# An attention loop: one ring of transposed Q, pass-one matmuls in pairs per key tile, and denominators inverted in four partition groups

### What does this kernel compute?

```python
def reference(x, W_attn, W_out, b_out, ffn...):
    xn = layernorm(x)
    q, k, v = split(xn @ W_attn)                     # (2, 16, 1024, 16), (2, 4, 1024, 16), (2, 4, 1024, 64)
    q, k = rope(q), rope(k)
    scores = einsum('bkgqd,bkld->bkgql', q.reshape(2, 4, 4, 1024, 16), k) / 16 ** 0.5
    probs = softmax(scores)                          # over 1024 keys
    ctx = einsum('bkgql,bkle->bkgqe', probs, v)
    attn = merge_heads(ctx) @ W_out + b_out
    return x + attn + moe_ffn(xn, ffn...)            # top 2 of 8 experts, plus the base network
```

### What was edited?

`T2` is gone. The transposed Q tiles form one ring of four in `QTs`, which both passes read; the negated maxima go to a small DRAM tensor (`md`) and from there by two transfers into one row of the ring's tile for each head (`send_max`). The pass-one matmuls come as one pair of heads in every key tile, right after the scores, and each of the two `ps_f` tiles now holds both heads of one half of the keys. `DEN` makes sixteen matmuls of 256 columns into four groups of 32 partitions instead of eight of 512 columns into two groups of 64. `invert` transposes half as many columns and takes the reciprocals of 128 x 8 values; eight transfers of 32 partitions x 8 values then copy them between the partition groups (`send_rden`), and VectorE spreads them in PSUM (`spread`) after the reduce of key tile 6. `K0` and `K1` move from slot 0 to 1, `T1` from 1 to 2; `DEN` stays in 3. The first pass-one work, which stands in the last steps of the expert network, begins two steps later (`TAIL`).

The diff, cut by declarations of semaphores and a few start values:

```diff
@@ -29,7 +29,7 @@
 ROWS = NF * P
 RING = 4
 LATE = 4
-TAIL = 16
+TAIL = 14
 ST = 64
 MCOL = 48
 PAIRS = NH // 2
@@ -72,6 +72,7 @@
         qd = nc.dram_tensor("qd", ((GROUPS + 1) * 2 * L, P), F32, kind="Internal").ap()
         kd = nc.dram_tensor("kd", ((GROUPS // 2 + 1) * L, 2 * ST), F32, kind="Internal").ap()
         vd = nc.dram_tensor("vd", ((GROUPS // 2 + 1) * L, 2 * DV), F32, kind="Internal").ap()
+        md = nc.dram_tensor("md", (2, 2 * QT, P), F32, kind="Internal").ap()
         cd = nc.dram_tensor("cd", ((UNITS + 1) * P, QH), F32, kind="Internal").ap()
...
@@ -151,7 +150,9 @@
         table = sb("table", [P, 1])
         rstd = sb("rstd", [P, NT])
         mpart = sb("mpart", [P, 2, QT * 2 * 2])
+        negm = sb("negm", [P, 2, 2, QT])
         den_t = xT[:, :, :].rearrange("p r c -> p (r c)")
+        rden_own = sb("rden_own", [P, QH // 64])
         rden_t = sb("rden_t", [P, QH // 32])
         lg = sb("lg", [P, NT, E])
...
@@ -228,13 +232,13 @@
-        PRO = [(-3, "T1"), (-3, "K0"), (-3, "K1"), (-2, "T1"), (-1, "T1"), (-1, "T2")]
-
-        SLOT = {"K0": 0, "K1": 0, "T1": 1, "DEN": 3, "T2": 5}
+        PRO = [(-3, "T1"), (-3, "K0"), (-3, "K1"), (-2, "T1"), (-1, "T1")]
+
+        SLOT = {"K0": 1, "K1": 1, "T1": 2, "DEN": 3}
         BODY = []
         for lu in range(8):
             k = {0: ["K0"], 1: ["K1"]}.get(lu % 4, [])
-            BODY += [(lu, n) for n in sorted(["T1", "T2", "DEN"] + k, key=lambda n: SLOT[n])]
+            BODY += [(lu, n) for n in sorted(["T1", "DEN"] + k, key=lambda n: SLOT[n])]
         def misc_index(it, lu, name):
@@ -248,7 +252,7 @@
                 return {-2: 4, -1: 5}[lu]
             if lu == 0:
                 return it * len(BODY) + len(PRO)
-            return misc_index(it, lu - 1, "T2") + 1
+            return misc_index(it, lu - 1, "T1") + 1
         def misc_of(lu, slot):
             return [n for l, n in BODY if l == lu and SLOT[n] == slot]
@@ -377,10 +381,35 @@
             load_x(NF - 1, (NF - 1) % 2)
             sp.wait_ge(t_misc, 3)
             load_k(0, 1)
+
+            def send_max(it, lu):
+
+                v = lu + 2
+                sp.wait_ge(t_negm, at(it, v, 1, 1))
+                sp.dma_start(md[v % 2].rearrange("c p -> p c"), negm[:, v % 2, :, :].rearrange("p e t -> p (e t)"),
+                             allow_slow_non_contiguous=True).then_inc(t_ms[v % 2], 16)
+                sp.wait_ge(t_ms[v % 2], 16 * (v // 2 + 1) if it is None else it * 64 + 16 * (v // 2 + 1))
+                for e in range(2):
+                    row = e * ST + MCOL
+                    sp.dma_start(QTs[row:row + 1, v % 4, :].bitcast(F32),
+                                 md[v % 2, e * QT:(e + 1) * QT, :].rearrange("(o t) p -> o (t p)", o=1)).then_inc(t_mx[v % 2], 16)
+
+            def send_rden(it, lu):
+
+                sp.wait_ge(t_rd, at(it, lu, 1, 1))
+                sp.wait_ge(t_rb, at(it, lu, 1, 1))
+                for e in range(2):
+                    for half in range(2):
+                        for r in range(2):
+                            src, dst = 32 * (2 * e + half), 32 * (2 * e + r)
+                            sp.dma_start(rden_t[dst:dst + 32, 8 * half:8 * half + 8], rden_own[src:src + 32, :]).then_inc(t_rx, 16)
+
+            send_max(None, -2)
             for n in (NF - 4, NF - 3, NF - 2, NF - 1):
                 store_y(n, n % 2)
             for h in range(2):
                 sp.wait_ge(f_ys[h], YS_ALL[h])
+            send_max(None, -1)
             sp.dma_start(wo, w_out.rearrange("(c p) d -> p c d", p=P)).then_inc(o_w, 16)
             with sp.Fori(0, UNITS // 8) as it:
                 for lu in range(8):
@@ -393,6 +422,8 @@
                     if lu % 4 == 2:
                         sp.wait_ge(t_misc, misc_index(it, lu - 1, "K1") + 1)
                         load_k(it, lu // 4 + 2)
+                    send_rden(it, lu)
+                    send_max(it, lu)
                     sp.wait_ge(t_nrm, at(it, lu, 1, 3))
                     sp.dma_start(cd[ds(at(it, lu, 1) * P, P), :], ctx_nrm[:, lu % 2, :]).then_inc(t_cst[lu % 2], 16)
...
@@ -428,6 +461,8 @@
                     load_ctx(t)
                 if t >= 2:
                     load_rows(t - 2)
+                if t == LATE + 1:
+                    send_rden(None, UNITS)
         @block.gpsimd
...
@@ -667,9 +703,7 @@
                 act.wait_ge(t_misc, misc_index(it, lu, name) + 1)
                 if name == "T1":
-                    dst = QT1[:, (lu + 3) % 2, :]
-                elif name == "T2":
-                    dst = QT2[:, (lu + 1) % 2, :]
+                    dst = QTs[:, (lu + 3) % 4, :]
                 else:
                     g2 = 0 if lu < 0 else (lu // 4 + 1) % 2
                     k = int(name[1])
@@ -941,11 +975,12 @@
                     ev_y(n - 1, (n0 + h - 1) % 2)
-            def reduce(it, lu, qt, e):
-
-                dve.wait_ge(t_p1, at(it, lu + 2, 16, 4 * qt + 3 + e))
-                V.tensor_reduce(mpart[:, lu % 2, 4 * qt + 2 * e:4 * qt + 2 * e + 2],
-                                ps_f[e][:, :].rearrange("p (c k) -> p c k", c=2), AX.X, ALU.max).then_inc(t_red, 2)
+            def reduce(it, lu, kt):
+
+                dve.wait_ge(t_p1, at(it, lu + 2, 16, 2 * kt + 2))
+                qt, kc = kt // 2, kt % 2
+                V.tensor_reduce(mpart[:, lu % 2, 4 * qt:4 * qt + 4].rearrange("p (e k) -> p e k", k=2)[:, :, kc],
+                                ps_f[kc][:, :].rearrange("p (e k) -> p e k", e=2), AX.X, ALU.max).then_inc(t_red, 2)
             def reduce_one(lu, j):
@@ -954,23 +989,28 @@
             def negmax(it, lu):
                 dve.wait_ge(t_red, at(it, lu + 2, 16, 16))
-                V.tensor_reduce(q_nat[:, (lu + 2) % 4, :, :].rearrange("p t (e c) -> p t e c", e=2)[:, :, :, MCOL].bitcast(F32R),
+                if it is not None:
+                    dve.wait_ge(t_mx[lu % 2], it * 128 + 32 * (lu // 2 + 1))
+                V.tensor_reduce(negm[:, lu % 2, :, :].rearrange("p e t -> p t e").bitcast(F32R),
                                 mpart[:, lu % 2, :].rearrange("p (t e k) -> p t e k", e=2, k=2),
                                 AX.X, ALU.max, negate=True).then_inc(t_negm, 1)
             def invert(it, lu):
                 dve.wait_ge(t_misc, misc_index(it, lu, "DEN") + 1)
-                V.transpose(den_t, ps_misc).then_inc(t_dt, 1)
+                V.transpose(den_t[:, 0:QH // 2], ps_misc[:, 0:QH // 2]).then_inc(t_dt, 1)
                 dve.wait_ge(t_dt, at(it, lu, 1, 1))
-                V.reciprocal(rden_t[:, :], den_t[:, ::32]).then_inc(t_rd, 1)
-                dve.wait_ge(t_rd, at(it, lu, 1, 1))
+                V.reciprocal(rden_own[:, :], den_t[:, 0:QH // 2:32]).then_inc(t_rd, 1)
+
+            def spread(it, lu):
+
+                dve.wait_ge(t_rx, at(it, lu, 128, 128))
                 V.transpose(ps_misc.rearrange("p (b j) -> p b j", j=32),
                             rden_t[:, :].unsqueeze(2).to_broadcast([P, QH // 32, 32])).then_inc(t_rb, 1)
             def normalise(it, lu):
-                dve.wait_ge(t_rb, at(it, lu, 1, 1))
+                dve.wait_ge(t_rb, at(it, lu, 1, 2))
                 dve.wait_ge(t_cev, at(it, lu, 1, 1))
                 dve.wait_ge(t_cst[lu % 2], 16 * (lu // 2) + 16 if it is None else it * 64 + (16 * (lu // 2) + 16))
                 V.tensor_tensor(ctx_nrm[:, lu % 2, :], ctx_raw[:, lu % 2, :], ps_misc, ALU.mult).then_inc(t_nrm, 1)
@@ -1002,15 +1042,14 @@
             dve.wait_ge(t_set, 3)
             with dve.Fori(0, UNITS // 8) as it:
                 for lu in range(8):
-                    for qt in range(2):
-                        reduce(it, lu, qt, 0)
-                        reduce(it, lu, qt, 1)
-                    invert(it, lu)
+                    for kt in range(8):
+                        reduce(it, lu, kt)
+                        if kt == 4:
+                            invert(it, lu)
+                        if kt == 6:
+                            spread(it, lu)
+                    negmax(it, lu)
                     normalise(it, lu)
-                    for qt in range(2, 4):
-                        reduce(it, lu, qt, 0)
-                        reduce(it, lu, qt, 1)
-                    negmax(it, lu)
             f = [0]
@@ -1031,6 +1070,8 @@
                 h = t % 2
                 if t == LATE:
                     invert(None, UNITS)
+                if t == LATE + 1:
+                    spread(None, UNITS)
                     normalise(None, UNITS)
                 dve.wait_ge(o_in[h], 32 * (t // 2 + 1))
                 olink(V.tensor_tensor(fa[:, h, :], fx[:, h, :], fy[:, h, :], ALU.add))
@@ -1201,17 +1242,15 @@
                     pe.wait_ge(t_q[v % 4], cnt)
                     for j in range(QT):
                         last = tr(ps_misc[:, j * P:(j + 1) * P], q_nat[:, v % 4, j, :], ident)
-                elif name == "T2":
-                    v = lu + 1
-                    pe.wait_ge(t_negm, at(it, v, 1, 1))
```

(43 more changed lines are left out.)

### What does the profiler show before the change?

The page is one execution under the profiler, slowest core; times in us unless marked ns, Lnnn a source line. Parts: engine busy times, 40 slices in busy tenths (PEclk is TensorE's granted clock), DMA queues, the critical chain, the costliest instruction groups (busy, mean ns, idle before and its releaser), DMA issues.

```text
span 1057.8 us, 17367 instructions
## 1 busy us (share of the span) xinstructions
PE 952.7 (90%) x4894; PEld 526.4 (50%) x4895; DVE 700.5 (66%) x986; ACT 454.9 (43%) x650; POOL 672.0 (64%) x372
## 2 busy tenths in 40 slices
PE   4775697999989999999999999999999999998776
PEld 3554586778877777333333333333333333332666
DVE  5848764455536665576766676766767676777887
ACT  2541122222223222556555565656565555655221
POOL 2539168134530001688988898989889898988643
PEclk9988899899989999999999999999999999999888
DMA  6898435133351112321203110222112221114665
GB/s 213 227 270 287 150 130 184 55 109 109 121 155 43 40 41 55 90 71 36 70 27 100 45 60 30 64 87 58 49 35 69 76 64 30 60 46 118 184 189 155
DMA packets 140912, 105.82 MB, mean 100 GB/s; under 512 B 36672, under 2 KB 130880, under 8 KB 140352
## 3 DMA queue, kind: packets, MB, share of 16 engines
q1 hardware_dynamic: 124768, 75.52, 24.6%
q10 hardware_dynamic: 11360, 15.08, 4.2%
q0 software_dynamic: 4736, 14.68, 4.2%
HBM read 57.28 MB, written 41.94 MB: 94 GB/s over the span
## 4 chain that ended last, share of the span: by engine, by line
PE 66%; DVE 10%; issue 7%; DMA 7%; POOL 4%; ACT 3%; SPq 2%; ACTq 0%; POOLq 0%; DVEq 0%
PE ps L1256 21%; PE ps_s L1248 8%; PE ps_f L1239 8%; PE ps L1133 7%; PE ps_f L1112 6%; PE ps L1213 5%; POOL xd L486 3%; ACT big L704 3%; PE ps_s L1112 3%; DMA wrk<-yd 2%; PE ps L1208 2%; PE ps L1203 2%; DMA xt_in<-xd 2%; DMA kd<-wrk 2%; PE ps_f L1119 2%
## 5 line engine op out<-in xcount | busy, mean ns | idle before, releaser
L947 DVE TENSOR_REDUCE mpart<-ps_f 128x2 f32<-128x1024 f32 x256 | 301.8, 1219 | 143.0 <-PE ps_f L1239 121.6
L704 ACT ACTIVATE big<-ps_s 128x1024 f32<-128x1024 f32 x256 | 262.2, 1024 | 188.5 <-PE ps_s L1248 188.3
L529 POOL TENSOR_TENSOR big<-big 128x1024 f32<-128x1024 f32 x128 | 299.1, 2376 | 0.6
L1256 PE MATMUL ps<-big,mid 128*64 128x512 f32 x1032 | 278.3, 618 | 0.8 <-DVE wrk L813 0.6
L539 POOL TENSOR_TENSOR big<-big 128x1024 f32<-128x1024 f32 x64 | 151.2, 2363 | 64.0 <-ACT big L704 64.0
L1248 PE MATMUL ps_s<-QT_r,KT_r 64*128 64x512 f32 x512 | 117.2, 449 | 8.1 <-ACT big L704 8.1
L1239 PE MATMUL ps_f<-KT_r,QT_r 64*128 64x512 f32 x512 | 95.8, 445 | 2.9 <-DVE mpart L947 2.9
L1239 PEld LDWEIGHTS ps_f<-KT_r,QT_r 64*128 64x128 f32 x512 | 39.1, 184 | 107.7 <-DVE mpart L947 69.5
L1256 PEld LDWEIGHTS ps<-big,mid 128*64 128x64 f32 x1032 | 51.0, 134 | 77.6 <-issue 75.8
L1248 PEld LDWEIGHTS ps_s<-QT_r,KT_r 64*128 64x128 f32 x512 | 49.0, 184 | 80.3 <-issue 75.5
L1112 PE MATMUL ps_f<-big_r,xT_hi 128*128 x232 | 76.8, 412 | 0.0
(11 more groups left out here) (161 smaller groups left out, 1426.8 us busy)
## 6 DMA issues: line engine op xcount, KB each, us to landing
mid<-qd SPq DMA_DIRECT2D x36, 256.0 KB, 2.9
cd<-big SPq DMA_DIRECT2D x33, 256.0 KB, 2.1
qd<-wrk SPq DMA_DIRECT2D x16, 512.0 KB, 3.3
big<-cd SPq DMA_DIRECT2D x16, 512.0 KB, 5.7
yd<-wrk SPq DMA_DIRECT2D x55, 128.0 KB, 1.7
mid<-kd SPq DMA_DIRECT2D x20, 256.0 KB, 4.0
xt_in<-xd SPq DMA_DIRECT2D x39, 128.0 KB, 2.1
big<-L_ffn_expert_gate_up ACTq DMA_DIRECT2D x4, 1024.0 KB, 8.6
```

The lines of the kernel that those rows point to most:

```text
L529: nc.gpsimd.tensor_tensor(o, o, probs[:, kt, :, :], ALU.add).then_inc(t_add, 1)
L704: nc.scalar.activation(probs[:, kt, :, :], ps_s[:, :].rearrange("p (h q) -> p h q", h=2), ACT.Exp, scale=SCALE).then_inc(t_e, 1)
L947: V.tensor_reduce(mpart[:, lu % 2, 4 * qt + 2 * e:4 * qt + 2 * e + 2], ps_f[e][:, :].rearrange("p (c k) -> p c k", c=2), AX.X, ALU.max).th ...
L1256: last = mm(ps_ctx[e * DV:(e + 1) * DV, :], v_nat[:, g2, kt, :], probs[:, kt, e, :], start=start, stop=stop)
```

### How long did it take before?

| | |
|---|---|
| time, median of 3 runs | 1060.66 us (1059.94 to 1063.91) |
| profiled execution | 1059.72 us |
| its span | 1057.8 us |
| PE (TensorE matmul) | 952.7 us busy, 90% |
| DVE (VectorE) | 700.5 us busy, 66% |
| POOL (GpSimd) | 672.0 us busy, 64% |
| ACT (ScalarE) | 454.9 us busy, 43% |
| DMA | mean 100 GB/s |

### What was predicted before the run?

A loop through VectorE and SyncE, about 16.7 us with K transposes, not TensorE's sum of about 15.8, was to set the unit. That kept 0.7 of 1.6 us a unit, 23 us in all: 1036 us, 8 in 10 between 1010 and 1065.

### Faster or slower?

The kernel now needs 17.5% more time.

The changed kernel takes 1246.7 us, the median of 4 runs (1243.79 to 1252.72), against 1061.22 us of the kernel before in the same runs: a ratio of 1.1751, with a 95% interval of 1.1699 to 1.1804. It is 17.5% slower.

The account below looks back on a forecast made before the run.

Parts of the forecast that it names:

- Removing the second transpose and spreading pass one: On TensorE's path: dropping Q's second transpose saves 0.59 us a unit, filling waits for the exponential perhaps 0.2 us.
- The denominators' matmuls: On TensorE's path: four partition groups side by side halve the denominators' 1.72 us a unit, saving 0.86 us.
- The unit before: Attention loop before the change: 17.42 us from one denominator step to the next, nearly all matmuls, 32 units.
- The eight transfers: Between the reciprocal and its spreading: 0.38 us an issue and 2.1 us to landing, about 5.1 us.
- The rest of VectorE's ring: From the transfers' landing to the next reciprocal: spreading, reduces, normalising, first key tiles and denominators, about 11.4 us.
- The maxima's path through DRAM has a unit of slack, but shares SyncE's order: Maxima stored to DRAM and loaded back: a unit of slack, SyncE's order shared, no time given for it.
- The strongest way to the other side: SyncE held by the 4-byte store, or small transfers landing two microseconds later: unit about 18 us, kernel about 1080; slower 0.22.
- the forecast ring: Loop through VectorE and SyncE in each unit: closes at about 16.5 us, 16.7 with the K transposes.

### Why was the prediction wrong?

The main cause: the change put two serial pieces of SyncE's work between VectorE's steps of each of the 32 units, the eight small transfers of the reciprocals and a store of 1024 four-byte maxima for which SyncE waits 8.8 to 11.6 us. The ring through both took 22.1 us a unit in the mean, where the unit before, set by TensorE, had taken 17.1. With neither (denominators as before, no transfers of maxima) the kernel took 1043.15 us, with the eight transfers alone 1152.02, with the store alone 1086.3, with both 1246.7. Two steps of the prediction failed, each by about as much. It forecast 1036 us; with the store in 32-byte pieces and nothing else altered the kernel took 1147.64, 112 us more (25 of them after the loop), and the 4-byte pieces add the other 99.

- **Removing the second transpose and spreading pass one** was priced at 0.59 us and perhaps 0.2 us a unit. Right: with these, and the denominators as before, the loop shrank from 546.6 to 523.3 us, 0.73 us a unit.
- **The denominators' matmuls** were to fall from 1.72 us by half. Right in kind: 1.00 us, but no longer on the path, since TensorE waits for the ring.
- **The unit before** was taken as 17.42 us from one unit that holds a K transpose; the mean was 17.1, so a unit of 16.7 would have saved some 12 us and not 23.
- **The eight transfers** were put at 5.1 us, from issues of 0.38 us and a landing of 2.1. The landing was even shorter, 1.75 us, but an issue takes 0.58 us and 0.05 us until the next. In a unit of the run without the store, VectorE began to spread the reciprocals 6.4 us after it had begun to compute them.
- **The rest of VectorE's ring is the first step that failed.** It was put at 11.4 us, from the landing to the next reciprocal, an estimate without its parts. In the same unit it took 14.0 us (707.91 to 721.91), in good part because TensorE pauses and the matmuls after the pause run at a granted clock of 0.50: two groups of four matmuls with V took 1.90 and 1.40 us instead of 1.01, and a transpose of Q 1.05 instead of 0.59, together 1.7 us. The prediction held every matmul at the full clock. That unit took 20.4 us and the mean was 19.2, not the 16.5 to 16.7 of the forecast. This ring alone turns the expected gain into a loss: 1152.02 us.
- **"The maxima's path through DRAM has a unit of slack, but shares SyncE's order" is the second.** The sum put this path at nothing. The data do have slack, but SyncE does not: it cannot issue the next unit's transfers while it waits for the store. With the store in 32-byte pieces the kernel took 99 us less. Part of what the store costs goes through VectorE: at the three ends of a round of eight units it stood 8.5 to 9.7 us, until about when the store was done, against 2.7 before the change; why is open.
- **The strongest way to the other side** named the wait for the store, but sized it at an 18 us unit and 1080 us, 1.5 above the forecast ring; the store held SyncE 8.8 us and more in each unit, and the mean unit was 22.1.
- **What follows the loop** was not in the sum. It grew by 36.9 us, from 85.5 to 122.4: the last store holds SyncE 11.00 us before the output's rows are loaded, and eight issues stand among those loads once more. With the eight transfers alone it is 111.0 us, and with neither still 93.9; where the 8.4 us above the kernel before come from was not followed up.

Moving SyncE's wait behind the next transfers did not help (1268.66 us): what is queued behind the store then landed late, the keys' loads in 12.7 us instead of 4.3, and VectorE and ScalarE paused for up to 7 us at a time, which no run explains. So this other place for the wait does not remove the cost of the store; storing it in larger pieces does.

### What carries over to other kernels?

Follow each queue's program order as one would an engine's: a wait in it for a transfer with slack still delays every later issue, and if one of those is awaited within the unit, both lie in one ring. Before a small value goes through DRAM, count the pieces that its access pattern makes, and the issues, rather than its bytes. And what saves a matmul engine 0.7 us isn't worth a round trip on which that engine then pauses, above all where it comes back at half its clock.

### What did the runs show of the hardware that was not expected?

- A 4 KB store of 1024 four-byte elements to DRAM holds SyncE for 8.8 to 11.6 us, the same 4 KB in 128 pieces of 32 bytes lands in 1.4 us; in the store that was looked at, the 1024 packets themselves had passed within 1.6 us of the issue. Where loads of 256 KB followed such a store in its queue, the keys' landed in 12.7 us instead of 4.3.
- While such a store was under way VectorE did not pass the end of a round of its loop: with the store alone it stood 10.2 to 10.6 us there and went on within 0.3 us of the store's release, against 2.7 us before the change. Why is open.
- Issuing a transfer of 1 KB takes SyncE longer than one of 256 KB: 0.58 us for each of the eight, 0.38 us for the context's store in the kernel before.
- In the run without the store TensorE paused for 1.76 us, up to 709.78 us, and from 712 to 718 us its granted clock was 0.50 to 0.52, the lower of its two levels (1.2 of 2.4 GHz); over the changed kernel's loop from 600 to 700 us it was 0.86 against 1.00 before.
- ScalarE and VectorE stood still together for up to 7 us where loads were queued behind the 4-byte store; why is open.
